# Second FFN: the next chunk's mask turned one bank later, and the last tile finished and stored without GpSimd

## The diff under test

In the second FFN the next chunk's mask is turned behind the last bank of the last tile, where it was turned one bank earlier; the first FFN keeps its place. For the last tile of the last chunk VectorE adds the two accumulators before the last bank, then adds the bank's two halves to that sum one after the other, the second straight into `xs`; GpSimd does not touch that tile. The last chunk is stored in four pieces of one tile, each as soon as its tile is ready.

```diff
+        total = yg[:, 0, :]
...
 def sync: slot
-                sp.wait_ge(q.x_ready, at(TPC * c + TPC))
-                sp.dma_start(s.out[:, tiles(c), :], s.xs[:, tiles(c), :]).then_inc(q.written, 16)
+                if isinstance(c, int) and c == last_slot:
+                    for t in range(TPC):
+                        if t < TPC - 1:
+                            sp.wait_ge(q.x_ready, at(TPC * c + t + 1))
+                        else:
+                            sp.wait_ge(q.closing, at(3))
+                        sp.dma_start(s.out[:, row(c, t), :], s.xs[:, row(c, t), :]).then_inc(q.written, 16)
+                else:
+                    sp.wait_ge(q.x_ready, at(TPC * c + TPC))
+                    sp.dma_start(s.out[:, tiles(c), :], s.xs[:, tiles(c), :]).then_inc(q.written, 16)
...
 def gpsimd: slot
-                add_tiles(c, (2, 3))
+                add_tiles(c, (2,) if isinstance(c, int) and c == last_slot else (2, 3))
...
 def tensor: experts
-                if (t, n) == (TPC - 1, 2) and exists(c + 1):
+                if (t, n) == (TPC - 1, 2 if first else 3) and exists(c + 1):
                     turn_mask(c + 1, 1 - par)
...
 def vector: combine
+            closes = not first and isinstance(c, int) and (c, t) == (last_slot, TPC - 1)
             for n in range(4):
+                if closes and n == 3:
+                    dve.wait_ge(q.combined, at(done + 6))
+                    dve.tensor_tensor(total[:], acc[t % 2][0][:], acc[t % 2][1][:], ALU.add).then_inc(q.closing, 1)
                 dve.wait_ge(q.ffn_bank, at(16 * c + 4 * t + n + 1))
...
                 for i in range(2):
                     dst = acc[t % 2][i]
+                    if closes and n == 3:
+                        dve.wait_ge(q.closing, at(i + 1))
+                        last = s.xs[:, row(c, t), :].rearrange("p a d -> p (a d)")
+                        dve.scalar_tensor_tensor(out=(dst[:], last)[i], in0=ring[n][:, i * D:(i + 1) * D],
+                                                 scalar=mask[par][:, t, 2 * n + i:2 * n + i + 1],
+                                                 in1=(total[:], acc[t % 2][0][:])[i],
+                                                 op0=ALU.mult, op1=ALU.add).then_inc(q.closing, 1)
+                        continue
```

More of the change, by code:

```diff
@@ L219, in ffn @@
         q.y_ready, q.scaled, q.x_shifted, q.x2_ready = sem("y_ready"), sem("scaled"), sem("x_shifted"), sem("x2_ready")
-        q.written = sem("written")
+        q.written, q.closing = sem("written"), sem("closing")
     if first:
@@ L446, in sync @@
         else:
-            sp.wait_ge(q.written, at(16 * NCH))
+            sp.wait_ge(q.written, at(16 * (NCH - 1 + TPC)))
     def gpsimd(pool):
```

## The program it belongs to

```python
x = x + 0.5 * ffn(layernorm(x)); x = x + attn(layernorm(x)); x = x + 0.5 * ffn(layernorm(x))

def ffn(x):
    gamma = softmax(einsum('btd,ed->bte', x, w_router) + b_router)
    _, expert_ids = top_k(gamma, 2)
    mask = (expert_ids[..., None] == arange(8)).any(axis=-2)
    y_all = einsum('btd,eod->bteo', x, w_experts) + b_experts
    return einsum('bte,bteo->bto', mask, y_all)
```

## Baseline

| what | value |
|---|---|
| time, median of 3 | 1021.81 us (1019.46 to 1022.9) |
| profiled execution | 1021.86 us, span 1020.1 us |
| TensorE matmul busy | 966.9 us, 95% of the span |
| VectorE busy | 833.7 us, 82% |
| ScalarE busy | 512.4 us, 50% |
| GpSimd busy | 264.5 us, 26% |
| expert products of the second FFN (L354, c_xt) | 190.2 us busy, 768 matmuls |
| combines of the second FFN (L999, c_acc) | 81.6 us busy, 192, of 477 ns |

### Its profile

The page is one execution under the profiler, slowest core; times in us unless marked ns, Lnnn a source line. Parts: engine busy times, 40 slices in busy tenths (PEclk is TensorE's granted clock), DMA queues, the critical chain, the costliest instruction groups (busy, mean ns, idle before and its releaser), DMA issues.

```text
span 1020.1 us, 18105 instructions
## 1 busy us (share of the span) xinstructions
PE 966.9 (95%) x5602; PEld 575.7 (56%) x5602; DVE 833.7 (82%) x2444; ACT 512.4 (50%) x1053; POOL 264.5 (26%) x289
## 2 busy tenths in 40 slices
PE   6899999999888699999999999999998899999997
PEld 5678887888665233333333333333344677777776
DVE  5677776767675999999999999999767788888775
ACT  4225434442322277777777777777774333232310
POOL 1012202221420412222122121221342443434211
PEclk9999999999996699999999999999999899999999
DMA  6201101113113412222222223322320111110001
GB/s 224 83 1 63 63 0 62 63 41 84 62 43 82 126 40 66 75 68 72 70 70 72 75 76 75 76 75 76 95 54 13 43 63 63 62 56 21 7 21 41
DMA packets 55058, 64.27 MB, mean 63 GB/s; under 512 B 13776, under 2 KB 37312, under 8 KB 54976
## 3 DMA queue, kind: packets, MB, share of 16 engines
q1 hardware_dynamic: 54384, 62.47, 21.5%
q10 hardware_dynamic: 592, 0.80, 0.2%
HBM read 41.30 MB, written 21.23 MB: 61 GB/s over the span
## 4 chain that ended last, share of the span: by engine, by line
PE 86%; DVE 8%; issue 2%; ACT 2%; DMA 1%; POOL 1%; DVEq 0%; SPq 0%; POOLq 0%; ACTq 0%
PE bank L354 39%; PE bank L1503 14%; PE bank L1330 14%; PE bank L1487 13%; PE bank L800 2%; PE bank L346 2%; DMA v_all<-L_ffn_w_experts 1%; ACT b_probs L1466 1%; DVE bank L1357 1%; DVE c_acc L999 1%; PE bank L751 1%; DVE a_acc L999 1%; DVE b_neg L1361 1%; DVE a_st L309 1%; DVE c_wins L970 0%
## 5 line engine op out<-in xcount | busy, mean ns | idle before, releaser
L1466 ACT ACTIVATE b_probs<-bank 128x512 f32<-128x512 f32 (+1 forms) x608 | 302.3, 585 | 122.2 <-PE bank L1487 121.8
L1330 PE MATMUL bank<-b_ks,b_qs 96*128 96x512 bf16 (+3 forms) x768 | 226.4, 337 | 18.5 <-DVE b_neg L1357 6.2
L1357 DVE CUSTOM_DVE_ANT_0 bank<-bank,b_below 128x384 f32<-128x384 f32 (+3 forms) x512 | 234.9, 516 | 7.7 <-PE bank L1330 6.1
L1487 PE MATMUL bank<-b_qs,b_ks 99*128 99x512 bf16 (+3 forms) x768 | 214.0, 330 | 4.7 <-ACT b_probs L1466 4.6
L354 PE MATMUL bank<-we,c_xt 128*128 128x512 f32 x768 | 190.2, 403 | 2.3 <-DVE c_acc L999 2.3
L354 PE MATMUL bank<-we,a_xt 128*128 128x512 f32 x768 | 190.5, 402 | 1.7 <-DVE a_acc L999 1.7
L1440 POOL TENSOR_SCALAR_AFFINE_SELECT b_probs<-b_probs 128x512 f32<-128x512 f32 x128 | 83.7, 654 | 327.7 <-ACT b_probs L1466 327.7
L354 PEld LDWEIGHTS bank<-we,c_xt 128*128 128x128 f32 x768 | 143.6, 191 | 34.5 <-DVE c_acc L999 2.8
L1361 DVE TENSOR_REDUCE b_neg<-bank 128x1 f32<-128x512 f32 x256 | 160.6, 679 | 3.0 <-PE bank L1330 1.6
L354 PEld LDWEIGHTS bank<-we,a_xt 128*128 128x128 f32 x768 | 143.0, 191 | 30.6 <-DVE a_acc L999 1.8
L1503 PE MATMUL bank<-b_probs,b_vs 128*32 128x512 f32 (+3 forms) x1536 | 154.9, 498 | 0.8 <-POOL b_probs L1440 0.8
(11 more groups left out here) (133 smaller groups left out, 881.1 us busy)
## 6 DMA issues: line engine op xcount, KB each, us to landing
b_qs<-q_parts SPq DMA_DIRECT2D x96, 128.0 KB, 3.0
b_ks<-k_parts SPq DMA_DIRECT2D x96, 128.0 KB, 3.1
q_parts<-a_part SPq DMA_DIRECT2D x16, 384.0 KB, 2.7
k_parts<-a_part SPq DMA_DIRECT2D x16, 384.0 KB, 2.6
att_num<-b_oev SPq DMA_DIRECT2D x64, 64.0 KB, 2.2
c_num<-att_num SPq DMA_DIRECT2D x8, 512.0 KB
c_rec<-att_rec SPq DMA_DIRECT2D x16, 256.0 KB
out<-xs SPq DMA_DIRECT2D x8, 512.0 KB, 3.1
```

Of the source, the lines that this page charges most:

```text
L1330: last = nc.tensor.matmul(ms[bank][:, a * width:(a + 1) * width], qs[g.u][0:ROWS, c, i * P:(i + 1) * P], ks[g.u][0:ROWS, c, lo:lo + width] ...
L1357: last = dve.tensor_tensor_reduce(part, part, below[:, CH - width:CH], -1.0, 3.0e38, ALU.add, ALU.min, dst[:, a, :])
L1466: act.activation(probs[b % 4][:, heads[0]:heads[0] + hp, 0:width], es[exp_bank(g, unit)][:, 0:hp * width].rearrange("p (h w) -> p h w", w= ...
L1487: last = nc.tensor.matmul(es[exp_bank(g, unit)][:, a * width:(a + 1) * width], ks[g.u][:, c, j * P:(j + 1) * P], qs[g.u][:, c, first_q:fir ...
```

## Forecast, written ahead of the run

TensorE was taken to set the pace in the second FFN, with a chain without it in the last microseconds. The end's 1.6 us plus the mask's net 1.2 us took 2.8 us off 1021.8, giving 1019.0 us (1016.9 to 1021.3).

## Measured

Change in run time: -0.33%.

The changed kernel took 1018.07 us, the median of 8 runs (1013.32 to 1019.5); the kernel before, run beside it, 1021.52 us (8 runs). The ratio is 0.9967, with a 95% interval from 0.9954 to 0.9981: 3.4 us faster (0.0033 x 1021.52). The profiled execution spans 1016.3 us, after 1020.1 us before. In the new kernel's lines the mask's turn is L753 (L744 before), the bias product L760 (L751), the expert products L355 (L354), the combine L1020 (L999), GpSimd's add L480 (L471); L999 and L1010 are now the new sum and the closing combines.

What follows compares the result with a forecast made beforehand.

Steps and rivals of the forecast that it cites:

- two separate savings: Second FFN: 1.6 us won at the span's end plus 1.2 us net at chunk boundaries, 2.8 us off 1021.8 us.
- The end: Behind the last bank: 0.7 us won without GpSimd's add, 0.8 to 1.0 us from the smaller store, together 1.6 us.
- the add's removal: Last tile: GpSimd's add and handover leave the path, VectorE ends at about 1016.05, so 0.7 us are won.
- the two dependent combines: Last bank on VectorE: 0.87 us becomes nearly twice a single combine of 0.48 us and a handover.
- the store of 128 instead of 512 KB: Last store: 512 KB lands in 3.1 us, 64 KB in 2.2 us, so 0.8 to 1.0 us were counted as won.
- The waits for the mask: Chunk boundaries, second FFN: TensorE's five waits for VectorE's mask, 1.8 us in all, should go with the later turn.
- The prediction's other side: All seven boundaries pay 0.6 us, 4.2 us; VectorE's pace returns none of the 1.8 us; 1024.4 us; slower's chance 0.06.
- The price in front of the last two chunks: No projection there, so bias waits up to 0.6 us for the turned mask; one already waits; 0.6 us lost.
- the boundaries' term: Chunk boundaries, second FFN: 1.8 us of mask waits won, 0.6 us lost before the last two chunks, net 1.2 us.

## Looking back

### Why the prediction was right

The prediction was 1019.0 us (1016.9 to 1021.3); the kernel took 1018.07 us, against 1021.52 us before. It expected two separate savings, 1.6 us at the end and 1.2 us at the chunk boundaries, and both are there. Between the second bias product of chunk 0 and that of chunk 7 the kernel after is 1.55 us shorter, and from there to the end of the span about 1.9 us, 3.5 us together, where the ratio of the times (0.9967) gives 3.4 us. With the turn's place alone changed the kernel took 0.9984 of the time before, and only the stretch between these two products became shorter (197.54 us, from 199.11). With the end alone changed it took 0.9986, and only the end did (14.78 us, from 16.68). So the outcome has two causes of nearly equal size, and neither takes from the other: TensorE no longer stops for VectorE's mask at five chunk boundaries, and behind the last bank there is a smaller store and no GpSimd.

The mechanism was right. That the sum came so near is in part luck: at the boundaries one term was 0.9 us too small and another, of 0.7 us, was not counted, and the two nearly cancel. Of the chances given, the largest (0.50) was on a change within 0.3%; the measured 0.33% falls just outside, into faster by over 0.3% (0.44), and the interval of the measurement (0.19 to 0.46%) reaches into both.

**The end: right, the store a little too small.** The path behind the last bank was VectorE's combine, GpSimd's add, SyncE's store, with nothing beside it. The prediction gave 0.7 us to the add's removal; about 0.7 us is what the end gained beyond the store in four pieces alone. It put the two dependent combines at 1.06 us; they took 1.00 us. It gave 0.8 to 1.0 us to the store of 128 instead of 512 KB; that edit alone gave about 1.2 us. The price had been taken as the difference between the landing times of a 512 KB store (3.1 us, a median) and a 64 KB store of another tensor (2.2 us). The last 512 KB store landed in 2.9 us and the 128 KB stores in 1.7 us, faster than the smaller one, and the difference of these two is the 1.2 us. The landing time of another tensor's store was not a lower bound.

The Trainium skill ("DMA: Bandwidth & Descriptors", section "Anatomy of one DMA — SWDGE (gpsimd) path") gives a DMA of GpSimd's path about 2.0 us fixed and bytes at 436 GB/s. By that, 384 KB less would be worth an estimated 0.9 us. This store is issued by SyncE, where about 1.2 us were won and a whole 128 KB landed in 1.7 us, so the figures of that path don't carry over to this queue here.

**The waits for the mask: right in kind, too small in size.** The prediction took the five waits of 1.8 us out and nothing more. From the turn of the logits to the first bias product of the next chunk, the five boundaries with a projection became shorter by 0.36, 0.67, 0.49, 0.71 and 0.50 us, 2.73 us in all. Each stop cost about 0.2 us more than the idle time shown at it. The kernel before shows why, in its turn from chunk 1 to chunk 2, where TensorE stopped, and its turn from chunk 6 to chunk 7, where it did not (L354 are the products before the turn, L744 is the turn, weight load and product; in brackets the idle time):

```profile
840.09 4.45 PE L354 MATMUL bank<-we,c_xt 128*128 128x512 f32 x18
845.00 0.10 PEld L744 LDWEIGHTS bank<-ident_b,c_mask 128*128 128x128 bf16 x1 [0.91 <-DVE c_mask L980]
845.01 0.23 PE L744 MATMUL bank<-ident_b,c_mask 128*128 128x128 bf16 x1 [0.47 <-DVE c_mask L980]
845.09 1.66 PE L354 MATMUL bank<-we,c_xt 128*128 128x512 f32 x6
...
986.21 4.45 PE L354 MATMUL bank<-we,c_xt 128*128 128x512 f32 x18
990.50 0.10 PEld L744 LDWEIGHTS bank<-ident_b,c_mask 128*128 128x128 bf16 x1 [0.28 <-issue]
990.50 0.23 PE L744 MATMUL bank<-ident_b,c_mask 128*128 128x128 bf16 x1
990.54 1.65 PE L354 MATMUL bank<-we,c_xt 128*128 128x512 f32 x6
```

Without a stop the turn starts 4.29 us after the first of the 18 products, 0.16 us before the row of products ends. With the stop it starts after 4.92 us, so it came 0.63 us late, of which the product's row shows only the 0.47 us behind that end. The weight load's idle time says the same, 0.91 us against 0.28 us at the turn without a stop. The next bank's products then started 0.08 us behind the turn instead of 0.04 us, which makes the 0.67 us that this boundary gained. The Trainium skill ("TensorE: Matmul & The Clock Gate", section "Step-by-step: what each phase is for") says that weight loads can be pulled ahead of products in flight. At the turn itself no such lead is seen, stopped (845.00 and 845.01) or not (990.50 and 990.50), so a lost lead of its weight load is not what made the difference.

**What was not counted: VectorE takes some back.** Of the 2.73 us, 0.68 us are gone again within the next chunk, in chunks 2 to 4 (0.20, 0.21 and 0.27 us longer from the first bias product to the next turn of the logits). In chunk 2 the trace after shows at what (L1020 is the combine, L355 the products of the next tile):

```profile
855.35 2.43 DVE L1020 SCALAR_TENSOR_TENSOR c_acc<-bank,c_mask,c_acc 128x256 f32<-128x256 f32 x6
855.49 5.41 PEld L355 LDWEIGHTS bank<-we,c_xt 128*128 128x128 f32 x24 [0.21 <-DVE c_acc L1020]
```

TensorE now comes to the next tile before VectorE has combined a bank of the ring, and its weight load waits 0.21 us for it. The same place has no such wait before the change, and chunks 3 and 4 have it too. The waits of TensorE's weight loads for VectorE's combine from 810 to 1001 us, the kernel before and the kernel after (0.8 us of each is the wait in front of chunk 6 that is told below):

```profile
PEld bank L354 <- DVE c_acc L999: 0.8, 1, 0.8
...
PEld bank L355 <- DVE c_acc L1020: 1.4, 4, 0.8
```

The prediction's other side, in which VectorE sets the pace anyway, thus held for a quarter of what was won.

**The price in front of the last two chunks: right.** There the bias product follows the turn with no projection between, and the prediction charged one wait of up to 0.6 us for ScalarE's copy of the mask. The timeline of the kernel after, in front of chunk 7 (L753 is the turn, L578 ScalarE's copy, L760 the bias product):

```profile
989.53 0.23 PE L753 MATMUL bank<-ident_b,c_mask 128*128 128x128 bf16 x1
989.80 0.28 ACT L578 ACTIVATE c_mask_t<-bank 128x128 bf16<-128x128 bf16 x1 [10.88 <-PE bank L753]
990.13 0.11 PEld L760 LDWEIGHTS bank<-bias_rows,c_mask_t 128*128 128x128 bf16 x2 [0.50 <-ACT c_mask_t L578]
```

From the second bias product of chunk 6 to that of chunk 7 the time grew from 23.46 to 23.97 us; with the turn put back for the masks of chunks 6 and 7 it was 23.46 us again. Into chunk 6 nothing changed, 26.99 us in all three kernels. There TensorE waits 0.5 us for VectorE's combine right behind the bias product, before the change and after it, as the prediction had said of one of the two places. It charged 0.6 us for both together; 0.5 us were lost.

So the boundaries' term came out as 2.7 won, 0.7 given back and 0.5 lost, where 1.8 won and 0.6 lost were expected. The strongest way to the other side, all seven boundaries paying the wait for the turned mask, did not come: where a projection of 3.5 us stands between, the turned mask was there in time.

**What scatters.** From the start of the span to the second bias product of chunk 0 it took between 802.75 and 805.39 us in six traces, though no edit touches what runs there. This is more than either effect, so a span alone would have misled here; stretches between the same two instructions tell the two parts apart.

### What to carry to other kernels

- A wait of the pacing engine in the middle of its stream is removed by giving it work that is ready. What the wait costs is read by when the next instruction starts, against a place without the wait: here 2.73 us at five places that show 1.8 us of idle time.
- Then look at what the next engine in line, nearly as busy, holds up (0.68 us here), and at the places where nothing stands between the moved work and its first reader (0.5 us here).
- Behind the last product the work here was a chain: put the finish on the engine that already holds the data, do its independent part before the last bank arrives, and make the last store smaller. Here the store of 128 instead of 512 KB alone was worth about 1.2 us; smaller pieces were not tried.
- Effects of 0.1 to 0.2% are read between the same two instructions of the traces, with each part changed alone, and not from spans.

### What the runs showed that was not expected

- A 128 KB store of `xs` landed in 1.7 us, and a 64 KB store of `att_num` in 2.2 us.
- Two combines that depend on each other took from 1013.16 to 1014.16, 1.00 us, and two independent ones 0.88 us: the dependence cost about 0.12 us, so that chaining them was cheap beside GpSimd's 0.72 us.
- Stopping TensorE for a mask cost 2.73 us at five places that show 1.8 us of idle time: each stop about 0.2 us beyond it, the short ones (0.19 us) as the long (0.49 us).
